# Six program-wide fences replaced by waits on lists of buffers, in a Transformer layer on eight cores

## What was changed

All six executions of `p.fence()` (one after the weight preparation, two per sequence around the output projection, one between the sequences) are taken out. In their place some operations name further buffers as written, so that the tracker orders them behind the last use of memory that they overlay. No arithmetic changes.

```diff
+    WPRE = lambda: [B("wst", 0), B("wst", 1), B("wqq"), B("wtn"),
+                    B("wtp", 0), B("wtp", 1)]
+    ATTN_SET = lambda: ([B("q", j) for j in range(CC)] +
+                        [B("k", j) for j in range(CC)] +
+                        [B("vtm", h) for h in range(H)] +
+                        [B("ofm", j) for j in range(CC)] +
+                        [B("vtm_ones"), B("vch"), B("stag"), B("otmp"),
+                         B("t1"), B("exps", 0), B("exps", 1), B("exps", 2),
+                         B("wpb")])
+    FFN_SET = lambda: ([B("xifm", k) for k in range(GT)] +
+                       [B("h", k) for k in range(GT)] +
+                       [B("ts", pp, sl) for pp in range(2) for sl in range(2)] +
+                       [B("ds", 0), B("ds", 1), B("hifm"), B("xn2"), B("xqt"),
+                        B("silu"), B("hqt", 0), B("hqt", 1), B("hq2", 0),
+                        B("hq2", 1)])
+    X2ALL = lambda: [B("x2", t) for t in range(KT)]
...
     prep_weight("d", WD, C, INNER, SDT, 2, "sync")
-    p.fence()
...
 def layernorm(..., extra_writes=()):        # the Square activation
-                reads=[src_buf, bc, bsq], writes=[bsq, bc])
+                reads=[src_buf, bc, bsq], writes=[bsq, bc] + list(extra_writes))
...
     for s in range(BL):
-        if s > 0:
-            p.fence()
...                                           # load of a row tile of x
-                  writes=[bxs])
+                  writes=[bxs] + X2ALL() + WPRE())
...                                           # ScalarE writes q, k or v
-                     reads=[pbuf(fcp + tw % 4), B("bqkv")], writes=[bd])
+                     reads=[pbuf(fcp + tw % 4), B("bqkv")],
+                     writes=[bd, B("wpb")] + WPRE() + FFN_SET())
...                                           # v_tm copies, and its ones
-                             reads=[pbuf(pi)], writes=[B("vtm", h)])
+                             reads=[pbuf(pi)], writes=[B("vtm", h)] + WPRE())
-             writes=[B("vtm_ones")])
+             writes=[B("vtm_ones")] + WPRE())
...                                           # normalised output of a head
-                         reads=[B("otmp"), pbuf(po)], writes=[bd])
+                         reads=[B("otmp"), pbuf(po)],
+                         writes=[bd, B("wtp", 0), B("wtp", 1)])
...
         flush_norm()
-        p.fence()
+        qbufs = [B("q", jj) for jj in range(CC)]
+        trans_bufs = [B("xn1"), B("xs", 0), B("xs", 1), B("xn1t"), B("lnsq"),
+                      B("otmp"), B("stag"), B("t1"), B("exps", 0), B("exps", 1),
+                      B("exps", 2), B("wb", 0), B("wb", 1)]
...                                           # load of w_proj, load of x into x2
-                  writes=[B("wpb")])
+                  writes=[B("wpb")] + qbufs)
-                  writes=[B("x2", ti)])
+                  writes=[B("x2", ti)] + trans_bufs)
...
-        p.fence()
         mean_g = wcols[:, 0:1]
...                                           # ffn_a_sv
-                rstd, nmr, brs = layernorm(xt, bx, xq_tmp, k % 2, scratch_buf=B("xqt"))
+                rstd, nmr, brs = layernorm(xt, bx, xq_tmp, k % 2,
+                                           scratch_buf=B("xqt"),
+                                           extra_writes=ATTN_SET())
-                     reads=[bx, brs, B("xn2")], writes=[B("xn2")])
+                     reads=[bx, brs, B("xn2")], writes=[B("xn2")] + ATTN_SET())
...                                           # load into tstream
-                              writes=[B("ts", fp, sl)])
+                              writes=[B("ts", fp, sl)] + ATTN_SET())
...                                           # load into dstream
-                      writes=[B("ds", di)])
+                      writes=[B("ds", di)] + ATTN_SET())
```

More of the change, by code:

```diff
@@ L454, in build_program, with layernorm @@
     sb.release()
-    def layernorm(src_ap, src_buf, scratch, dbl, scratch_buf=None):
+    def layernorm(src_ap, src_buf, scratch, dbl, scratch_buf=None, extra_writes=()):
         ssq = colb[:, 0:1]
```

## The program it belongs to

```python
x = L0_attn_x                                  # (16, 2048, 1024) f32, two sequences per core
x = x + attn(layernorm(x))                     # 16 heads of 64
x = x + ffn(layernorm(x))                      # inner size 4096

def attn(x):
    qkv = (x @ w_qkv + b_qkv)                  # split into q, k, v
    q = q + (q @ a_q) @ b_q * 2.0              # per head, rank 16
    v = v + (v @ a_v) @ b_v * 2.0
    return softmax(q @ k.T / 8) @ v @ w_proj + b_proj

def weight_quant(w):                           # ternary
    scale = 1.0 / clip(mean(abs(w)), 1e-5)
    return clip(round(w * scale), -1, 1) / scale
def act_quant(x):                              # per row, 8 bits
    scale = 127.0 / clip(max(abs(x), axis=-1), 1e-5)
    return clip(round(x * scale), -128, 127) / scale
def bitlinear(x, w): return act_quant(x) @ weight_quant(w).T
def ffn(x): return bitlinear(silu(bitlinear(x, w_gate)) * bitlinear(x, w_up), w_down)
```

## Baseline

| | |
|---|---|
| median of 2 runs | 5886.49 us (5864.37 to 5908.6) |
| profiled execution, its own time | 5870.02 us |
| its span, slowest core (3) | 5868.5 us |
| spans of the eight cores | 5835.4 to 5868.5 us |
| mean granted TensorE clock, core 3 | 0.798 |
| busy: PE / DVE / ACT / POOL | 62% / 36% / 33% / 4% |
| chain that ended last: PE / DVE / DMA / issue / ACT | 50% / 19% / 13% / 9% / 8% |
| one group (g = 2, first sequence): gate and up / inner quantisation / down-projection | 2943 to 3056 / 3056 to 3120 / 3120 to 3181 us |

### Its profile

One profiled execution on the slowest core, in us unless ns is written; L12 is line 12 of the kernel. 1 busy time (PEld: TensorE's weight loads), 2 busy tenths in 40 slices (PEclk: granted clock), 3 DMA queues, 4 the chain that ended last, 5 costly groups with the idle time before them and its releaser, 6 DMA issues.

```text
span 5868.5 us, 50507 instructions; the slowest of 8 cores (5835.4 to 5868.5 us)
## 1 busy us (share of the span) xinstructions
PE 3610.3 (62%) x15622; PEld 1365.4 (23%) x15622; DVE 2084.4 (36%) x3439; ACT 1929.8 (33%) x2456; POOL 248.7 (4%) x325
## 2 busy tenths in 40 slices
PE   1112575666666466868685375566666548768686
PEld 0111221111111123334332132111111113333332
DVE  5665211233333254343432301233333244343432
ACT  1222322455555312231321331455555412222311
POOL 0001000000000000000000000000000000000000
PEclk9999976677777687979787686677777778879797
DMA  6774220000000132425232220000000033324251
GB/s 226 258 276 138 42 20 4 2 3 3 3 3 3 20 101 79 147 67 160 74 114 83 49 26 6 1 3 3 3 3 3 8 95 97 107 81 147 67 160 61
DMA packets 219316, 402.12 MB, mean 69 GB/s; under 512 B 73840, under 2 KB 139568, under 8 KB 217008
## 3 DMA queue, kind: packets, MB, share of 16 engines
q1 hardware_dynamic: 108832, 220.36, 11.6%
q0 software_dynamic: 110224, 178.54, 11.5%
HBM read 369.77 MB, written 41.94 MB: 70 GB/s over the span
## 4 chain that ended last, share of the span: by engine, by line
PE 50%; DVE 19%; DMA 13%; issue 9%; ACT 8%; DVEq 1%; ACTq 0%; POOLq 0%; SPq 0%
PE ps_all L701 8%; PE ps_all L866 8%; PE ps_all L859 8%; DVE o_tmp L664 7%; PE ps_all L554 6%; PE ps_all L956 5%; PE ps_all L713 4%; PE ps_all L668 4%; ACT exps L725 3%; DMA dstream<-s_dT 3%; PE ps_all L930 3%; DMA x<-x 2%; DVE hq L921 2%; DVE o_tmp L661 2%; DMA wp_st<-w_gate 1%
## 5 line engine op out<-in xcount | busy, mean ns | idle before, releaser
L725 ACT ACTIVATE exps<-ps_all 128x1024 bf16<-128x1024 f32 x1024 | 973.0, 1053 | 868.0 <-PE ps_all L719 866.0
L866 PE MATMUL ps_all<-tstream,xi_fm 128*128 128x512 bf16 x2048 | 785.8, 384 | 62.3 <-DMA tstream<-s_uT 62.3
L859 PE MATMUL ps_all<-tstream,xi_fm 128*128 128x512 bf16 x2048 | 787.1, 384 | 0.0
L701 PE MATMUL ps_all<-exps,v_tm 128*65 128x512 bf16 x2048 | 712.0, 431 | 40.5 <-ACT exps L725 40.4
L668 PE MATMUL ps_all<-o_tmp,ones_f 1*64 1x512 f32 x256 | 232.6, 1006 | 572.0 <-DVE o_tmp L664 572.0
L956 PE MATMUL ps_all<-dstream,hi_fm 128*128 128x512 bf16 x2048 | 468.2, 390 | 35.8 <-DMA dstream<-s_dT 28.0
L661 DVE COPY o_tmp<-ps_all 65x512 f32<-65x512 f32 x128 | 87.9, 687 | 982.2 <-PE ps_all L701 975.6
L664 DVE RECIPROCAL o_tmp<-o_tmp 1x512 f32<-1x512 f32 x128 | 428.0, 3344 | 13.2
L719 PE MATMUL ps_all<-q_fm,k_fm 64*128 64x512 bf16 x1024 | 431.6, 432 | 0.0
L713 PE MATMUL ps_all<-q_fm,k_fm 64*128 64x512 bf16 x1024 | 430.7, 431 | 0.0
L880 DVE SCALAR_TENSOR_TENSOR h_sb<-ps_all,colb,silu_t 128x512 bf16<-128x512 f32 x256 | 192.2, 751 | 582.5 <-ACT silu_t L876 461.4
(11 more groups left out here) (104 smaller groups left out, 3174.5 us busy)
## 6 DMA issues: line engine op xcount, KB each, us to landing
tstream<-s_gT SPq DMA_DIRECT2D x64, 1024.0 KB, 5.9
tstream<-s_uT POOLq DMA_DIRECT2D x64, 1024.0 KB, 8.8
wp_st<-w_gate SPq DMA_DIRECT2D x8, 4096.0 KB, 15.9
wp_st<-w_up SPq DMA_DIRECT2D x8, 4096.0 KB, 16.5
wp_st<-w_down SPq DMA_DIRECT2D x8, 4096.0 KB, 14.8
dstream<-s_dT SPq DMA_DIRECT2D x40, 768.0 KB, 4.5
dstream<-s_dT POOLq DMA_DIRECT2D x40, 768.0 KB, 5.2
xstage<-x SPq DMA_DIRECT2D x32, 512.0 KB, 3.8
```

Of the source, the lines that this page charges most:

```text
L701: (lambda l_, r_, po_, st_, sp_: lambda e: e.matmul(PS[0:65, po_, 0:QWS], l_, r_, start=st_, stop=sp_))(v_tm[:, kt, h, 0:65], exps[:, kt % ...
L725: (lambda d_, s_: lambda e: e.activation(d_, s_, AF.Exp, scale=ASCALE))(exps[:, kt % 3, :, :], PS[:, pa:pa + 2, 0:QWS]),
L859: (lambda l_, r_, k_, st_, sp_: lambda e: e.matmul(PS[:, k_, 0:FWS], l_, r_, start=st_, stop=sp_))(xi_fm[:, cc, k * 128:(k + 1) * 128], ts ...
L866: (lambda l_, r_, k_, st_, sp_: lambda e: e.matmul(PS[:, 4 + k_, 0:FWS], l_, r_, start=st_, stop=sp_))(xi_fm[:, cc, k * 128:(k + 1) * 128] ...
```

## Measured

Change in run time: +3.9%.

The kernel after took 6110.42 us (median of 11 runs, 6083.95 to 6165.64), against 5870.42 us before (median of 10 runs). The ratio is 1.0391, 95% interval 1.0344 to 1.0439: slower by 229 us on 5870.

A forecast was written before the change was run, and what follows sets the result against it. The prediction took TensorE's idle wait before the down-projection as bare critical path: 5886 + 246 (six waits) + 8 (first load pairs) - 2 (fences) = 6138, rounded up to 6140 us for small stalls, range 6095 to 6200.

The forecast's parts named there:

- The main cause: First down-projection load waits for the next group's LayerNorm: TensorE idles 41 us longer, six times, 246 us in all.
- The term for the first pair of gate and up loads: Start of each sequence's FFN: loads wait for the LayerNorm, landing about 2172 instead of before 2168; 4 us, twice.
- The gain from the removed fences: At the six removed fences: little opens up, as earlier transfers or the last projection matmul still hold; 1 to 2 us.
- the steady state of the weight loads: Later gate and up loads: a pair takes about 13 us in turn against 14 us of matmuls, so no stall.
- The pessimistic reckoning with 5.9 + 8.8 us: Later gate and up loads, at median landing times: a stall of about 1 us per pair, up to 60 us more.
- The remark that TensorE's clock had nothing to give back: Stage behind the idle time: TensorE at work 111.27 of 112 us at clock 0.99, so the delay is bare critical path.

## Afterwards

### Why the prediction was right, and what it missed

The prediction was 6140 us with a range of 6095 to 6200; the kernel took 6110.42 us, on the side and in the range that were forecast.

**The main cause is as forecast, and it is shown.** The load of the first down-projection weights writes the list of attention buffers, and so does the LayerNorm of the next group of rows, which is issued just before it. The tracker knows only names: it takes the LayerNorm on ScalarE for the last writer of memory that the load needs, and makes the load wait for it, though the two touch different tiles. A load that used to be prefetched some 87 us ahead is now issued 0.08 us after the LayerNorm's last pass, and TensorE idles 41 us longer in front of the down-projection, in three of four groups of both sequences. With the list taken off these loads alone the kernel took 5852.76 us (ratio to before 0.9941); with the LayerNorm writing it only for the first group, 5855.82 us (0.9973); with all fences kept and these two writes alone added to the old kernel, 6125.12 us (1.0438). The idle time in front of the down-projection matmuls is 35.8 us before, 283.0 us after, and 283.0 us in the kernel with fences, each on its slowest core. The reckoning of 41 us each, 246 us in all, measured 40 to 41 us each and 244 us in all. One detail of it was off without harm: the stage right behind the idle time is not gate and up, which the forecast named as full and unable to give anything back, but the down-projection. It gave nothing back either: with the transposes behind it, it took 69.8 to 81.1 us before and 69.8 to 81.9 after.

**The term for the first pair of gate and up loads had the right mechanism, at 5 us instead of 4.** On core 3 the last LayerNorm pass ended at 2159.13 before and the first up matmul, which must have both weights, ran at 2168.36, 9.2 us on. After, it is 2149.98 to 2164.26, 14.3 us. The chain has the gate load at 7.39 us, not 5.9, and the up load at 6.01 us behind it:

```profile
2150.11 7.39 DMA tstream<-s_gT
2157.60 0.50 issue
2158.11 6.01 DMA tstream<-s_uT
2164.26 0.59 PE ps_all L886
```

Counted from the first gate matmul, which does not wait for the up load, the stage is 4.4 and 3.6 us longer.

**The gain from the removed fences was put at 1 to 2 us in all; it was about 7 us, still small against the rest.** The projection stage with the LayerNorm behind it became 2.8 and 4.7 us shorter. One part is visible: ScalarE squares the first tile while VectorE is still adding the last projection, at 2112.20 beside an addition at 2112.15, where it used to start at 2122.04, behind the last addition of 2120.30 (two halves, 1.49 us). With the list written only by the first operations of the FFN stage (the LayerNorm of its first group and the first pair of gate and up loads; the down-projection loads kept it), the kernel without fences took 5886.41 us against 5882.43 for the old one beside it, a ratio of 1.0016 (0.9995 to 1.0038). So six fences, against the lists that took their place, had nothing to give in sum. At the projections the trace shows why: the transfers of w_proj and x on GpSimd's queue, one after the other, set the pace with and without the fence.

**The step that failed is the one that took the steady state of the weight loads to be neutral or worse: 25 us came back there, and the sum had no term for it.** No stall appeared, as was forecast: a pair of loads one after the other took 5.4 + 6.0 us by the medians, under the 14 us of matmuls, and TensorE stayed busy for 112.00 of 112 us. The pessimistic reckoning with 5.9 + 8.8 us was wrong because 8.8 us was the time of an up load beside a gate load, and not its own: with the queues chained it took 6.0 to 6.2 us; it took 8.3 us in the kernel that kept its fences and 8.4 in the one whose later gate and up loads left the list out, where the queues run free. The same goes for the stores of y. SyncE's timeline shows the first two gate loads of the next group, before and then after (the second is issued for 0.36 us at the row's end):

```profile
2919.69 5.61 SPq L851 DMA_DIRECT2D tstream<-s_gT  x2
```
```profile
3024.14 21.34 SPq L871 DMA_DIRECT2D tstream<-s_gT  x2
```

Before the change the second one was requested at 2924.94, just ahead of the first store of y at 2925.79, and the stores took 6.0 us in the median; after it, the request goes out at 3045.12, when the stores and the up load are through, and they take 3.0 us. The first up load stands behind the stores on GpSimd's queue and the matmuls behind that load, as TensorE's timeline shows, before and then after:

```profile
2943.37 0.59 PE L866 MATMUL ps_all<-tstream,xi_fm 128*128 128x512 bf16 x1 [8.53 <-DMA tstream<-s_uT]
```
```profile
3045.19 0.59 PE L886 MATMUL ps_all<-tstream,xi_fm 128*128 128x512 bf16 x1 [6.17 <-DMA tstream<-s_uT]
```

Over all eight cores the last store of a group took 7.0 us in the median before and 3.0 after; by the means that is 22 us over six groups, nearly the whole gain. So 2.5 to 5.8 us are saved per group: gate and up fell from 127 to 129.4 us to 122.8 to 124.7 us, six times. With the main fault repaired and the chain between the two queues kept, the kernel took 5855.82 us; with the chain cut as well, 5886.41 us, with stores at 7.2 us in place of 3.0 and the six stages 25 us longer: the gain was lost. The forecast added 252 us to 5886. The stages of the profiled executions, as medians over the cores, add up to 220 us, and of the 32 us between the two, 25 are this gain, 5 the removed fences and 2 the six waits. The whole kernels differ by 240 us by the medians, or 229 by the ratio, on 5870: the forecast also started 16 us too high. The gain also fits with two of the repaired kernels ending below the kernel before: with the list off the down-projection loads, and with the LayerNorm writing it only for the first group, these six stages are 23 and 21 us shorter than before. The Trainium skill, in the page "DMA: Bandwidth & Descriptors", section "Issuing engines are not separate DMA queues", states that transfers issued from different engines run on the same 16 DMA engines and interleave; the traces here agree, with 6.0 against 3.0 us for the same store.

**The remark that TensorE's clock had nothing to give back held.** The gate and up stage has a granted clock of 0.99 before and 0.98 after, the level of 2.4 GHz. The lower mean of the kernel after (0.788 against 0.798 on core 3) fits with the added idle stretches, in which it shows 0.50, the level of 1.2 GHz (2930 to 2965, no matmul in it); the mean was 0.801 again with the list taken off the down-projection loads.

What stays open: the prolongation at the first pair (8 us in all after the change, 10 in the two repaired kernels above) and the gain at the projections (7.5 us, and 5 to 8 there) were read from the stages and not tried one by one.

### What to carry to other kernels

When a fence is replaced by naming more buffers as written, look at who becomes the last writer: an operation that names a list which the next prefetch also names turns that prefetch into a wait for it, even if they share no byte. Such names belong only on the first operation of a stage on each engine or queue; the rest is ordered by the queue or the engine. And before removing a fence, read in the profile what waits there; before letting two queues run free of each other, see whether a transfer that somebody waits for runs beside one that nobody needs yet.

### What the runs showed that was not expected

More overlap of transfers was slower here: by core 3's medians the same 512 KB store took 3.0 us with only its sister stores beside it and 6.0 to 7.2 us with a 1 MB prefetch beside it too, and the one that took longer was the one on the critical path.

Two cores of a die can lose clock while the others do not. In the profiled execution of the kernel after, cores 4 and 5 took 431.8 and 431.3 us for the first q, k, v projections, the other six 407.8 to 409.6. The windows of core 5 and then of core 6, on the same die, over the same 60 us (busy time and count of PE, PEld, DVE, ACT, POOL; granted clock; DMA share; GB/s):

```profile
700.00:760.00 60.00, 60.00 (x231) 24.82 (x229) 0.00 (x0) 19.24 (x28) 6.11 (x7) 0.81 0.33 31
```
```profile
700.00:760.00 60.00, 59.74 (x274) 27.20 (x278) 0.00 (x0) 24.75 (x36) 7.89 (x9) 1.00 0.38 36
```

TensorE was at work nearly all the time on both, with 231 matmuls at a granted clock of 0.81, between the levels of 1.2 and 2.4 GHz, on the one and 274 at 1.00, the level of 2.4 GHz, on the other. Later in the same execution cores 6 and 7 took 145 us for the last gate and up stage, with a granted clock of 0.81 from 5830 to 5890, against 122 to 125 us on the others. The Trainium skill, in "TensorE: Matmul & The Clock Gate", Part 1, tells of a peak-current limit that takes a whole die to 13/16 of the clock (0.81) once three of its cores run dense matmuls; the height agrees, but here it showed on pairs of cores and in single stretches, while all eight cores ran the same stages of dense matmuls, core 3 at 0.98 and 0.99 in the two gate and up windows read. What sets it off was not tried.
